# Softmax scores in two halves of the array, one ring of PSUM banks, and a reordered schedule, in a two-layer attention kernel

## The chip, the cores and the metric

The kernel runs on one core of a Trainium2 chip. Time is device microseconds of one execution of the program. Before the change three runs took 2159.2, 2167.35 and 2167.55 us, median 2167.35.

## What is computed

Sixteen batches of a 512 x 256 residual stream pass through two layers, in float32. Each part normalises its input, scales and shifts it by row, and adds its output times a gate.

```python
# layer 0, attention: 16 heads of 16, causal softmax
q, k, v = x @ Wq.T, x @ Wk.T, x @ Wv.T            # per head 512 x 16
scores = where(causal, q @ k.T * 16 ** -0.5, -inf)
out = softmax(scores) @ v @ Wo.T
# layer 0, ffn: gelu(x @ W1) @ W2, W1 and W2 composed of 32 chosen low-rank products
# layer 1, attention: 16 heads, causal linear attention with elu + 1
# layer 1, ffn: x @ W.T + b + a low-rank product
```

## The kernel before

The program is a row of stages, each over all 16 batches: set-up, softmax attention (names soft_), composition of weights (comp_), ffn, linear attention (lin_), last layer (out_). A stage is written out engine by engine. `bodies` calls each engine's `body(b)`; steady bodies are a loop of two.

**The softmax stage.** A body has eight stretches p, a stretch five slots u, 40 slots in all (slot = 5p + u). In stretch p the *natural* scores of heads pair p of batch b (`scores`, L646) are made: queries on the partitions, keys along the row, causal blocks only, five units of 512 columns, packed as one matmul (512), two (384 + 128) or two (256 + 256). VectorE reduces each to row maxima (`maxima`, L571; each reduction's result is written by a read instruction behind it). The maxima of a pair are transposed by TensorE ("mt", L684), negated and copied by ScalarE into mrow (L523), and a DMA issued by ScalarE (L527) writes them as an extra row of `pack`. Two stretches later the *turned* scores of the same pair (`scores_t`, L661) are made with that row, so that the maximum is already taken off; ScalarE takes exp (L498) into pT, POOL zeroes the triangle (L476), and from the fourth stretch on TensorE multiplies by v (`values`, L675, 32-column tiles, two stretches for a group of four heads) into the bank pv. ScalarE copies pv to oT after the exp of unit 0 in every even stretch (L513); the next group's values wait for that copy.

A float32 product is kept exact by splitting operands in a high and a low part. A head's operands lie in `pack` as 3 x 16 = 48 rows. Before, head i of a group has rows 0 to 47 or 48 to 95 of a plane of its own and the other 48 rows are zero, filled once by POOL (L441, L443); matmuls use 96 or 97 rows. SP refills pack group by group (`fill`, L414, 12 DMAs for a group).

**PSUM.** Eight banks: nat 0 to 2 in turn for natural units, st 0 and 1 in turn for turned ones, pv, and gen 0 and 1, which all other products share in the order of the list SHARED. An entry is (what, part, batch offset, slot): "qk" and "v" projections, "o" the output projection, "hT", "aT", "nrm" transpositions, "mt" the maxima. Bank j % 2 belongs to entry j, and TensorE waits until the entry two before has been read (`bank_free`). ACT_STEPS and DVE_STEPS say how many slots later ScalarE and VectorE take each result (`due`).

**The norm** (class Norm, all stages): VectorE makes mean and variance + eps (L190), POOL the power -1/2 (`rsqrt`, L194), VectorE then -mean x rstd (`shift_of_mean`, L198), ScalarE normalises with both (L212).

Of the kernel before, what the change touches and what calls it, by code (L numbers as in the profile page):

```python
# [36 lines left out]
MAX_ROW = 2 * ROWS  # L37
# [107 lines left out]
class Norm:  # L145


    def __init__(self, m, x_in, consts, scale, shift, copies):
# [7 lines left out]
        self.nmr = m.sb("ln_nmr", [P, T])  # L156
        self.n = m.sb("ln_n", [P, T, D])
# [23 lines left out]
    def variance(self, e, b):  # L181

        since(e, self.s["normed"], T * b)
        e.wait_ge(self.s["bn_done"], T * (b + 1))

        e.sem_inc(self.s["aggregating"], 1)
        for t in range(T):
            e.bn_aggr(self.mv[:, t, :], self.stats[:, t, :]).then_inc(self.s["mv_done"], 1)  # L188
        e.wait_ge(self.s["mv_done"], T * (b + 1))
        e.tensor_scalar(self.veps[:], self.mv[:, :, 1], LN_EPS, None, ALU.add).then_inc(self.s["veps_done"], 1)  # L190

    def rsqrt(self, e, b):
        e.wait_ge(self.s["veps_done"], b + 1)
        e.tensor_tensor(self.rstd[:], self.veps[:], self.k["minus_half"][:], ALU.pow).then_inc(self.s["rstd_done"], 1)  # L194

    def shift_of_mean(self, e, b):
        e.wait_ge(self.s["rstd_done"], b + 1)
        e.scalar_tensor_tensor(self.nmr[:], self.mv[:, :, 0], -1.0, self.rstd[:], ALU.mult,  # L198
                               ALU.mult).then_inc(self.s["nmr_done"], 1)

    def all_statistics(self, e, b):
# [3 lines left out]
        self.shift_of_mean(e, b)  # L205
# [79 lines left out]
def softmax_phase(nc, m, n, x_in, x_out, weights, norm, gates, consts):  # L285
# [3 lines left out]
    pack = m.sb("pack", [P, 2, HEADS, S], F32R)  # L289
# [6 lines left out]
    h = norm.h[0]  # L296
# [12 lines left out]
    nat = [m.ps(f"nat{i}") for i in range(3)]  # L309
    st = [m.ps(f"st{i}") for i in range(2)]  # L310
# [5 lines left out]
        o_ready qk_hi_done qk_lo_done v_done exp0_done exp1_done mrow_done pv_copied aT_hi_done aT_lo_done max_done  # L316
# [5 lines left out]
    SHARED = [("hT", 0, 1, 0), ("mt", 7, -1, 2), ("hT", 1, 1, 3), ("nrm", 1, -1, 5), ("mt", 0, 0, 7), ("qk", 0, 1, 8),  # L322
# [9 lines left out]
    ACT_STEPS = {"mt": (("mt", 0),), "hT": (("hT", 1),), "v": (("v", 1),), "aT": (("aT", 1),),  # L332
                 "qk": (("qk_hi", 1),)}
    DVE_STEPS = {"hT": (("hT", 1),), "nrm": (("nrm", 1),), "aT": (("aT", 2),), "o": (("o", 1),),
                 "qk": (("qk_lo", 1),)}
# [5 lines left out]
    def bank_of(j):  # L341
        return gen[j % 2]

    def bank_free(e, j, b):

        at, body = j - 2, b
        while True:
# [4 lines left out]
            what, part, off, _ = SHARED[at]  # L352
            if valid(body + off, n):
# [3 lines left out]
            at -= 2  # L357

    def nat_bank(i):

        return nat[i % 3 if i < 39 else 1]

    def nat_before(i):

        return {0: -4, 1: -1, 2: -2, 39: 37}.get(i, i - 3)

    def due(steps, b, slot_):

        for j, (what, part, off, at) in enumerate(SHARED):
            for step, later in steps.get(what, ()):  # L370
                bb = b + off - (at + later) // SLOTS
                if (at + later) % SLOTS == slot_ and valid(bb, n):
                    yield step, part, bb, bank_of(j)

    def exps_done(e, b, unit):

        for i in range(2):
            since(e, s[f"exp{i}_done"], 20 * b + (unit + 2 - i) // 2)

    def pair_of(b, p):  # L380

        return (b, p - 2) if p >= 2 else (b - 1, p + 6)
# [5 lines left out]
    def head(p, gi):  # L388
        return 2 * p + gi

    with nc.Block() as block:

        @block.sync
        def _(e):
# [4 lines left out]
            def fill(bt, G):  # L399
# [1451 lines left out]
```

## Time and profile before

| | |
|---|---|
| profiled execution | 2162.95 us |
| its span | 2161.2 us |
| granted TensorE clock, mean | 0.946 |
| TensorE busy | 88% |
| VectorE busy | 67% |
| ScalarE busy | 49% |
| POOL busy | 23% |

The rest of the 2162.95 us lies around the span. The softmax stage runs from about 37 to 910 us, the composition to 1070, the ffn to 1450, linear attention to 2000, the last layer to the end. Shares are averages over these stages; matmuls overlap, so that the start of one to the start of the next says what one costs. Their ends are modelled.

### The profile page before, as it was taken

Reading aid. Unit: us, or ns where it says so; the run is one execution under the profiler, and the core shown is the slowest. Engines: PE = TensorE matmul, PEld = TensorE weight load, DVE = VectorE, ACT = ScalarE, POOL = GpSimd, SP = SyncE. Lnnn points to the kernel's source line nnn. Section 1 sums busy time; section 2 is a strip of 40 time slices with the busy share of each in tenths; the row PEclk is TensorE's granted clock in tenths of the full one; section 3 lists DMA queues with packets and bytes.
Section 4 is the critical chain, followed back from the end, with each engine's and each line's share of the span. In section 5 each row is a group of like instructions: output and inputs, shape, how many; then the busy total and the mean of one; then the engine's idle time right before and its main releaser. Section 6 shows DMA issues by size and latency. Waiting matters only on the chain. (4 is left out here: it accounts for less than half of the span.)

```text
span 2161.2 us, 50791 instructions
## 1 busy us (share of the span) xinstructions
PE 1901.3 (88%) x16538; PEld 1542.8 (71%) x16538; DVE 1439.4 (67%) x4213; ACT 1066.0 (49%) x2001; POOL 502.1 (23%) x723
## 2 busy tenths in 40 slices
PE   5799999999999999759799999979989988899466
PEld 3567667667766676548699999967877877787366
DVE  5578777778787787535466666656665756566387
ACT  1466666666665665424333333325544544454265
POOL 3222222222222222200011111121222222222133
PEclk8799999999999999979899999989999999999698
DMA  3444444444444443258421111101212111111243
GB/s 104 86 88 94 92 95 96 91 96 94 97 92 92 89 85 82 60 143 201 134 69 39 58 39 39 39 30 34 65 34 65 41 57 35 64 56 46 105 146 116
DMA packets 81180, 172.32 MB, mean 80 GB/s; under 512 B 19341, under 2 KB 31078, under 8 KB 80742
## 3 DMA queue, kind: packets, MB, share of 16 engines
q1 hardware_dynamic: 78950, 169.41, 30.3%
q8 instruction: 109, 1.79, 0.4%
q10 hardware_dynamic: 2048, 0.53, 0.1%
q14 instruction: 73, 0.60, 0.1%
HBM read 85.39 MB, written 33.62 MB: 55 GB/s over the span
## 5 line engine op out<-in xcount | busy, mean ns | idle before, releaser
L571 DVE CUSTOM_DVE_ANT_0 soft_nat<-soft_nat,soft_neg_mask 128x512 f32<-128x512 f32 (+3 forms) x1024 | 479.5, 516 | 144.6 <-PE soft_nat L646 132.4
L498 ACT ACTIVATE soft_pT<-soft_st 128x512 f32<-128x512 f32 x640 | 375.1, 598 | 321.4 <-PE soft_st L661 319.0
L476 POOL TENSOR_SCALAR_AFFINE_SELECT soft_pT<-soft_pT 128x256 f32<-128x256 f32 (+1 forms) x384 | 177.0, 482 | 617.8 <-ACT soft_pT L498 576.0
L661 PE MATMUL soft_st<-soft_pack 97*128 97x512 f32 (+3 forms) x1024 | 291.4, 347 | 23.9 <-DMA soft_pack<-soft_mrow 22.1
L646 PE MATMUL soft_nat<-soft_pack 96*128 96x512 f32 (+3 forms) x1024 | 282.0, 337 | 12.6 <-DVE soft_mcol L571 8.8
L646 PEld LDWEIGHTS soft_nat<-soft_pack 96*128 96x128 f32 x1024 | 175.5, 193 | 58.2 <-issue 26.8
L661 PEld LDWEIGHTS soft_st<-soft_pack 97*128 97x128 f32 x1024 | 166.8, 192 | 48.5 <-DMA soft_pack<-soft_mrow 41.1
L1543 ACT ACTIVATE ffn_g<-ffn_up 128x512 f32<-128x512 f32 x128 | 76.5, 597 | 220.5 <-PE ffn_up L1590 219.6
L675 PE MATMUL soft_pv<-soft_pT,soft_vaug 128*32 128x512 f32 (+3 forms) x2048 | 166.8, 444 | 1.5 <-ACT soft_oT L513 1.5
L898 POOL TENSOR_SCALAR_AFFINE_SELECT lin_pT<-lin_pT 128x512 f32<-128x512 f32 x128 | 78.5, 634 | 338.5 <-ACT lin_pT L920 338.5
L989 DVE TENSOR_TENSOR lin_pT<-lin_st,lin_tri 128x512 f32<-128x512 f32 x128 | 82.3, 685 | 94.8 <-PE lin_st L1070 93.3
L571 DVE DVE_READ_ACCUMULATOR2_ANT soft_mcol<- 128x1 f32 x1024 | 145.0, 142 | 0.0
L1603 PE MATMUL ffn_down<-ffn_w_hi,ffn_g_hi 128*128 128x256 f32 x512 | 143.2, 280 | 0.0
L1603 PE MATMUL ffn_down<-ffn_w_lo,ffn_g_hi 128*128 128x256 f32 x512 | 143.0, 279 | 0.0
L1603 PE MATMUL ffn_down<-ffn_w_hi,ffn_g_lo 128*128 128x256 f32 x512 | 142.7, 279 | 0.0
L675 PEld LDWEIGHTS soft_pv<-soft_pT,soft_vaug 128*32 128x32 f32 x2048 | 54.1, 110 | 103.8 <-issue 99.9
L1567 DVE CAST ffn_g_hi<-ffn_g 128x512 fp32r<-128x512 f32 x128 | 58.8, 460 | 82.4 <-ACT ffn_g L1543 81.7
L1569 DVE TENSOR_TENSOR ffn_g_lo<-ffn_g,ffn_g_hi 128x512 fp32r<-128x512 f32 x128 | 103.2, 806 | 4.4
L1070 PE MATMUL lin_st<-lin_qT,lin_km 32*128 32x128 f32 x2048 | 82.2, 293 | 25.5 <-issue 25.5
L194 POOL TENSOR_TENSOR ffn_ln_rstd<-ffn_ln_veps,top_minus_half 128x4 f32<-128x4 f32 x16 | 16.3, 1016 | 376.2 <-DVE ffn_ln_veps L190 376.2
L1603 PEld LDWEIGHTS ffn_down<-ffn_w_hi,ffn_g_hi 128*128 128x128 f32 x512 | 96.4, 188 | 5.6
L1603 PEld LDWEIGHTS ffn_down<-ffn_w_lo,ffn_g_hi 128*128 128x128 f32 x512 | 96.1, 188 | 5.8
(235 smaller groups left out, 4360.8 us busy)
## 6 DMA issues: line engine op xcount, KB each, us to landing
soft_pack<-soft_split SPq DMA_DIRECT2D x768, 64.0 KB, 2.3
soft_ln_x<-in_x SPq DMA_DIRECT2D x16, 512.0 KB, 3.6
soft_xres<-in_x SPq DMA_DIRECT2D x16, 512.0 KB, 4.0
x_after<-soft_xres SPq DMA_DIRECT2D x16, 512.0 KB, 2.6
comp_raw<-in_b SPq DMA_DIRECT2D x32, 256.0 KB, 4.6
comp_raw<-in_a SPq DMA_DIRECT2D x32, 256.0 KB, 4.2
ffn_x<-x_after SPq DMA_DIRECT2D x16, 512.0 KB, 3.9
x_after<-ffn_x SPq DMA_DIRECT2D x16, 512.0 KB, 2.8
```

The lines of the kernel that those rows point to most:

```text
L476: e.affine_select(out=part, in_=part, pattern=[[0, part.shape[1]], [1, P]], compare_op=ALU.is_ge, fill=0.0, base=0, channel_multiplier=-1) ...
L498: e.activation(dst, bank[:], ACT.Exp, scale=float(HD) ** -0.5).then_inc(s[f"exp{i}_done"], 1)
L571: mm = e.tensor_tensor_reduce(bank[:, at:at + keys], bank[:, at:at + keys], neg_mask[:, S - keys:S], 1.0, LOWEST, ALU.add, ALU.max, cols[: ...
L646: mm = e.matmul(bank[:, at:at + keys], pack[0:MAX_ROW, 0, hd, P * t:P * t + P], pack[0:MAX_ROW, 1, hd, 0:keys], start=(i == 0), stop=True, ...
L661: mm = e.matmul(bank[:, at:at + S - P * t], pack[0:rows, 1, hd, P * t:P * t + P], pack[0:rows, 0, hd, P * t:S], start=True, stop=True, ski ...
L675: mm = e.matmul(pv[32 * hd:32 * hd + 32, P * j:S], vaug[par][:, j, 4 * G + hd, :], pT[G % 2][:, sl, at:at + S - P * j], start=(j == 0), st ...
L898: e.affine_select(out=rows, in_=rows, pattern=[[0, T], [1, P]], compare_op=ALU.is_ge, fill=0.0, base=0, channel_multiplier=-1).then_inc(s[ ...
L989: e.tensor_tensor(pT[part % 2][:, i, :].rearrange("p (t x) -> p t x", t=T), st[i][:].rearrange("p (t x) -> p t x", t=T), tri[:].rearrange( ...
L1070: mm = e.matmul(st[a][:, cols], km[rows, ev, c, cols], qT[rows, c, cols], start=True, stop=True, tile_position=(32 * a, 0), skip_group_che ...
L1543: e.activation(g32[:, j % 2, :], up[j % 2][:], ACT.Gelu_apprx_tanh).then_inc(s["gelu_done"], 1)
L1569: e.tensor_tensor(g[1][:, j % RING, :], g32[:, j % 2, :], g[0][:, j % RING, :].bitcast(F32), ALU.subtract).then_inc(s["g_lo_done"], 1)
L1603: mm = e.matmul(bank[:, t % 2 * D:(t % 2 + 1) * D], g[z][:, j % RING, t * P:(t + 1) * P], w2[a][:, j, :], start=(i == 0 and j == 0 and t % ...
```

## The change

- `pack` has half as many planes. A head lies in rows 0 to 48 or 64 to 112 of a plane it shares with another head (`region`); pairs p with p // 2 even lie in the lower half, the others in the upper one. Matmuls use 48 or 49 rows, without a tile position. POOL fills only rows 32 to 63 and 96 to 127 of the key planes with ones; nothing is zeroed.
- Natural and turned matmuls are issued alternately, by one function, in the order 0|0, 1|1, natural 2, then a visit to SHARED and the values, then turned 2, 3|3, 4|4 and another visit to SHARED.
- Five banks form one ring, each with one natural and one turned unit as its users.
- SHARED is written anew: a projection and the pair's own "mt" at each last slot, a transposition at each slot 5p + 2. One gen bank is for projections, one for transpositions and maxima. "v" and qk part 3 move from the batch before into the batch's own body; the norm's h has two copies for that. ScalarE takes its results in the slot they are made in, maxima first, and its exp of unit 2 behind them.
- The norm: VectorE writes -mean beside the variance, and POOL multiplies it by rstd right after making that.

```diff
     def variance(self, e, b):
...
+        e.tensor_scalar(self.minus_mean[:], self.mv[:, :, 0], -1.0, None, ALU.mult).then_inc(self.s["veps_done"], 1)
         e.tensor_scalar(self.veps[:], self.mv[:, :, 1], LN_EPS, None, ALU.add).then_inc(self.s["veps_done"], 1)
     def rsqrt(self, e, b):
-        e.wait_ge(self.s["veps_done"], b + 1)
+        e.wait_ge(self.s["veps_done"], 2 * (b + 1))
         e.tensor_tensor(self.rstd[:], self.veps[:], self.k["minus_half"][:], ALU.pow).then_inc(self.s["rstd_done"], 1)
-
-    def shift_of_mean(self, e, b):
         e.wait_ge(self.s["rstd_done"], b + 1)
-        e.scalar_tensor_tensor(self.nmr[:], self.mv[:, :, 0], -1.0, self.rstd[:], ALU.mult,
-                               ALU.mult).then_inc(self.s["nmr_done"], 1)
+        e.tensor_tensor(self.nmr[:], self.minus_mean[:], self.rstd[:], ALU.mult).then_inc(self.s["nmr_done"], 1)
...
-    pack = m.sb("pack", [P, 2, HEADS, S], F32R)
+    pack = m.sb("pack", [P, 2, HEADS // 2, S], F32R)
...
-    nat = [m.ps(f"nat{i}") for i in range(3)]
-    st = [m.ps(f"st{i}") for i in range(2)]
+    ring = [m.ps(f"ring{i}") for i in range(5)]
...
+    SHARED = [("nrm", 1, -1, 2, 1), ("qk", 3, 0, 4, 0), ("mt", 0, 0, 4, 1), ("hT", 0, 1, 7, 1), ("v", 0, 0, 9, 0),
+              ("mt", 1, 0, 9, 1), ("hT", 1, 1, 12, 1), ("v", 1, 0, 14, 0), ("mt", 2, 0, 14, 1), ("nrm", 2, -1, 17, 1),
+              ("qk", 0, 1, 19, 0), ("mt", 3, 0, 19, 1), ("nrm", 3, -1, 22, 1), ("qk", 1, 1, 24, 0), ("mt", 4, 0, 24, 1),
+              ("aT", 0, -1, 27, 1), ("qk", 2, 1, 29, 0), ("mt", 5, 0, 29, 1), ("aT", 1, -1, 32, 1), ("o", 0, -1, 34, 0),
+              ("mt", 6, 0, 34, 1), ("nrm", 0, 0, 37, 1), ("o", 1, -1, 39, 0), ("mt", 7, 0, 39, 1)]
...
+    ACT_STEPS = {"mt": (("mt", (0,) * 8),), "hT": (("hT", (0, 0)),), "v": (("v", (0, 0)),), "aT": (("aT", (0, 0)),),
+                 "qk": (("qk_hi", (0,) * 4),)}
+    DVE_STEPS = {"hT": (("hT", (2, 2)),), "nrm": (("nrm", (0,) * 4),), "aT": (("aT", (0, 0)),), "o": (("o", (3, 0)),),
+                 "qk": (("qk_lo", (3,) * 4),)}
...
+    USERS = ((("natural", 0), ("turned", 2)), (("turned", 0), ("natural", 3)), (("natural", 1), ("turned", 3)),
+             (("turned", 1), ("natural", 4)), (("natural", 2), ("turned", 4)))
...
+    def region(p, gi):
+        return TILE * (p // 2 % 2), HEADS4 * (p // 4) + 2 * (p % 2) + gi
...
-            for G in range(4):
-                heads = slice(HEADS4 * G, HEADS4 * G + HEADS4)
-                e.memset(pack[0:MAX_ROW, :, heads, :].bitcast(F32), 0.0).then_inc(s["pads_set"], 1)
-                e.wait_ge(s["pads_set"], 2 * G + 1)
-                e.memset(pack[MAX_ROW:P, 1, heads, :].bitcast(F32), 1.0).then_inc(s["pads_set"], 1)
-                e.wait_ge(s["pads_set"], 2 * G + 2)
+            for i in range(2):
+                top = TILE * i + TILE // 2
+                e.memset(pack[top:top + TILE // 2, 1].bitcast(F32), 1.0).then_inc(s["pads_set"], 1)
+                e.wait_ge(s["pads_set"], i + 1)
...
+            def scores(b, p, natural_u, turned_u):
...
+                for i in range(2):
+                    if i < len(natural):
+                        gi, t, at = natural[i]
+                        keys = P * (t + 1)
+                        top, hd = region(p, gi)
+                        rows = slice(top, top + ROWS)
+                        mm = e.matmul(ring_of["natural", natural_u][:, at:at + keys], pack[rows, 0, hd, P * t:P * t + P],
+                                      pack[rows, 1, hd, 0:keys], start=(i == 0), stop=True, skip_group_check=True)
...
+                    if i < len(turned):
+                        gi, t, at = turned[i]
+                        top, hd = region(q, gi)
+                        rows = slice(top, top + ROWS + 1)
...
+                        mm = e.matmul(ring_of["turned", turned_u][:, at:at + S - P * t], pack[rows, 1, hd, P * t:P * t + P],
+                                      pack[rows, 0, hd, P * t:S], start=True, stop=True, skip_group_check=True)
...
                 for p in range(8):
...
+                    scores(b, p, 0, 0)
+                    scores(b, p, 1, 1)
+                    scores(b, p, 2, None)
+                    visit(5 * p + 2)
+                    bg, G = group_of(b, p - p % 2)
+                    if valid(bg, n):
+                        values(bg, G, p % 2, par if p >= 4 else 1 - par)
+                    scores(b, p, None, 2)
+                    scores(b, p, 3, 3)
+                    scores(b, p, 4, 4)
+                    visit(5 * p + 4)
```

## Rows read from the trace of the kernel before

**Rows 1.** Windows: from:to, length, busy us (x instructions) of each engine, granted clock, DMA.
```profile
500.00:600.00 100.00, 95.18 (x710) 70.44 (x710) 79.35 (x308) 62.00 (x126) 27.55 (x53) 1.00 0.44 95
1200.00:1225.00 25.00, 25.00 (x164) 22.56 (x163) 16.50 (x34) 9.69 (x17) 3.74 (x3) 1.00 0.12 42
2100.00:2125.00 25.00, 19.65 (x123) 18.64 (x123) 20.46 (x54) 15.20 (x26) 8.22 (x7) 0.81 0.41 144
```
**Rows 2.** Timeline of POOL, softmax stage: start us, us, engine, line, operation.
```profile
99.52 1.01 POOL L194 TENSOR_TENSOR soft_ln_rstd<-soft_ln_veps,top_minus_half 128x4 f32<-128x4 f32 x1
...
669.66 1.02 POOL L194 TENSOR_TENSOR soft_ln_rstd<-soft_ln_veps,top_minus_half 128x4 f32<-128x4 f32 x1
```
**Rows 3.** Timeline of TensorE over one stretch (neighbours of one line merged).
```profile
501.96 0.60 PE L688 MATMUL soft_gen<-top_ident,soft_oT 128*128 128x128 f32 x4
502.31 0.48 PE L646 MATMUL soft_nat<-soft_pack 96*128 96x384 f32 x2
502.63 0.50 PE L661 MATMUL soft_st<-soft_pack 97*128 97x128 f32 x2
502.97 0.40 PE L646 MATMUL soft_nat<-soft_pack 96*128 96x512 f32 x1
...
503.43 0.27 PE L684 MATMUL soft_gen<-top_ident,soft_mcol 128*72 128x128 f32 x1
503.63 1.28 PE L675 MATMUL soft_pv<-soft_pT,soft_vaug 128*32 128x384 f32 x16
504.85 0.50 PE L646 MATMUL soft_nat<-soft_pack 96*128 96x384 f32 x2
...
506.95 0.41 PE L646 MATMUL soft_nat<-soft_pack 96*128 96x256 f32 x2
```
**Rows 4.** Timeline of weight loads, linear attention's scores in four 32-row tiles.
```profile
1605.11 0.98 PEld L1070 LDWEIGHTS lin_st<-lin_qT,lin_km 32*128 32x128 f32 x32 [0.17 <-issue]
```
**Rows 5.** Timeline of VectorE over the same stretch.
```profile
502.58 0.68 DVE L571 CUSTOM_DVE_ANT_0 soft_nat<-soft_nat,soft_neg_mask 128x512 f32<-128x512 f32 x1
...
503.18 0.60 DVE L571 CUSTOM_DVE_ANT_0 soft_nat<-soft_nat,soft_neg_mask 128x384 f32<-128x384 f32 x1
...
503.69 0.33 DVE L571 CUSTOM_DVE_ANT_0 soft_nat<-soft_nat,soft_neg_mask 128x128 f32<-128x128 f32 x1
...
507.54 0.43 DVE L571 CUSTOM_DVE_ANT_0 soft_nat<-soft_nat,soft_neg_mask 128x256 f32<-128x256 f32 x1 [1.12 <-PE soft_nat L646]
```
**Rows 6.** Timeline of ScalarE: the oT copy and its successor; a maxima copy and issue.
```profile
469.89 0.59 ACT L513 ACTIVATE soft_oT<-soft_pv 128x512 f32<-128x512 f32 x1
470.37 0.61 ACT L536 ACTIVATE soft_split<-soft_gen 128x512 fp32r<-128x512 f32 x1
...
802.71 0.25 ACT L523 ACTIVATE soft_mrow<-soft_gen 8x128 fp32r<-8x128 f32 x1
802.99 0.65 ACTq L527 DMA_DIRECT2D soft_pack<-soft_mrow  x1
803.68 0.60 ACT L498 ACTIVATE soft_pT<-soft_st 128x512 f32<-128x512 f32 x1 [0.72 <-PE soft_st L661]
```
**Rows 7.** Timelines of POOL, SP and TensorE at the softmax stage's start.
```profile
62.53 1.02 POOL L194 TENSOR_TENSOR soft_ln_rstd<-soft_ln_veps,top_minus_half 128x4 f32<-128x4 f32 x1
...
50.13 15.57 SPq L414 DMA_DIRECT2D soft_pack<-soft_split  x24
...
67.13 0.63 PE L646 MATMUL soft_nat<-soft_pack 96*128 96x512 f32 x1
```
**Rows 8.** Timeline of VectorE, TensorE and ScalarE in the last stage.
```profile
2081.54 1.22 DVE L198 SCALAR_TENSOR_TENSOR out_ln_nmr<-out_ln_mv,out_ln_rstd 128x4 f32<-128x4 f32 x1 [0.91 <-POOL out_ln_rstd L194]
2084.10 0.49 PE L1771 MATMUL out_out<-out_bias_rows,out_pick 128*128 128x512 f32 x1 [2.90 <-DVE out_ln_h_lo L238]
2091.27 0.50 PE L1771 MATMUL out_out<-out_bias_rows,out_pick 128*128 128x512 f32 x1 [1.16 <-DVE out_ln_h_lo L238]
...
2095.80 0.78 ACT L231 ACTIVATE out_ln_h_hi<-out_hT,top_mods 128x512 fp32r<-128x512 f32 x1
```

More of the change, by code:

```diff
@@ L351, in bank_free @@
                 return
-            what, part, off, _ = SHARED[at]
-            if valid(body + off, n):
+            what, part, off, _, bank = SHARED[at]
+            if bank == SHARED[j][4] and valid(body + off, n):
                 sem, per = READ[what]
@@ L356, in bank_free, with earlier, ring_free @@
                 return
[L357 to L365, printed above, removed]
+            at -= 1
+    USERS = ((("natural", 0), ("turned", 2)), (("turned", 0), ("natural", 3)), (("natural", 1), ("turned", 3)),
+             (("turned", 1), ("natural", 4)), (("natural", 2), ("turned", 4)))
+    ring_of = {user: ring[i] for i, users in enumerate(USERS) for user in users}
+    def earlier(b, p, pairs):
+        return (b, p - pairs) if p >= pairs else (b - 1, p - pairs + 8)
+    def ring_free(e, b, p, user):
+        first, second = next(users for users in USERS if user in users)
+        at = [(b, p, first)] if user == second else []
+        for back in (1, 2):
+            at += [(*earlier(b, p, back), second), (*earlier(b, p, back), first)]
+        for bb, pp, (kind, u) in at:
+            if kind == "natural" and valid(bb, n):
+                e.wait_ge(s["max_done"], 40 * bb + 5 * pp + u + 1)
+                return
+            bb, pp = earlier(bb, pp, 2) if kind == "turned" else (bb, pp)
+            if kind == "turned" and valid(bb, n):
+                e.wait_ge(s["exp_done"], 40 * bb + 5 * pp + u + 1)
+                return
     def due(steps, b, slot_):
-        for j, (what, part, off, at) in enumerate(SHARED):
+        for j, (what, part, off, at, _) in sorted(enumerate(SHARED), key=lambda entry: entry[1][0] != "mt"):
             for step, later in steps.get(what, ()):
-                bb = b + off - (at + later) // SLOTS
-                if (at + later) % SLOTS == slot_ and valid(bb, n):
+                bb = b + off - (at + later[part]) // SLOTS
+                if (at + later[part]) % SLOTS == slot_ and valid(bb, n):
                     yield step, part, bb, bank_of(j)
-    def exps_done(e, b, unit):
-        for i in range(2):
-            since(e, s[f"exp{i}_done"], 20 * b + (unit + 2 - i) // 2)
     def pair_of(b, p):
-        return (b, p - 2) if p >= 2 else (b - 1, p + 6)
+        return earlier(b, p, 2)
     def group_of(b, p):
         return (b, p // 2 - 2) if p >= 4 else (b - 1, p // 2 + 2)
-    def head(p, gi):
-        return 2 * p + gi
+    def region(p, gi):
+        return TILE * (p // 2 % 2), HEADS4 * (p // 4) + 2 * (p % 2) + gi
     with nc.Block() as block:
@@ L497, in exp_unit @@
                 dst = pT[q // 2 % 2][:, q % 2, 512 * u:512 * u + 512]
-                e.activation(dst, bank[:], ACT.Exp, scale=float(HD) ** -0.5).then_inc(s[f"exp{i}_done"], 1)
+                e.activation(dst, ring_of["turned", u][:], ACT.Exp, scale=float(HD) ** -0.5).then_inc(s["exp_done"], 1)
             def body(b, par, half_b):
@@ L564, in maxima @@
                 e.sem_inc(s["reducing"], 1)
[L565 removed]
+                bank, cols = ring_of["natural", u], mcol[:, p % 2, :]
                 g = u // 2
@@ L631, in _ @@
         def _(e):
-            def packed(b, p, u):
-                if p % 2 == 0 and u == 0:
-                    e.wait_ge(s[f"packed{p // 2}"], PACKED * (b + 1))
-            def scores(b, p, u):
-                packed(b, p, u)
-                since(e, s["max_done"], 40 * b + nat_before(5 * p + u) + 1)
-                bank = nat_bank(5 * p + u)
-                h0, h1 = head(p, 0), head(p, 1)
-                parts = [[(h0, 3, 0)], [(h0, 2, 0), (h0, 0, 384)], [(h1, 3, 0)], [(h1, 2, 0), (h1, 0, 384)],
-                         [(h0, 1, 0), (h1, 1, 256)]][u]
-                for i, (hd, t, at) in enumerate(parts):
-                    keys = P * (t + 1)
-                    mm = e.matmul(bank[:, at:at + keys], pack[0:MAX_ROW, 0, hd, P * t:P * t + P],
-                                  pack[0:MAX_ROW, 1, hd, 0:keys], start=(i == 0), stop=True, skip_group_check=True)
-                mm.then_inc(s["nat_ready"], 1)
@@ L679, in values, with shared @@
                     mm.then_inc(s["pv_ready"], 1)
-            def shared(what, part, bb, bank):
+            def shared(what, part, bb, bank, h):
                 if what == "mt":
```

102 lines of the change are left out of this document (42 added, 60 removed), and 4 rows, old and new, of the table SHARED.

## The prediction, made before the result was known

> **What bounds the kernel now.** I read the windows first, then the timelines of TensorE, VectorE and ScalarE over one stretch, then the waits of the stages that the edits to the norm touch.
>
> The softmax stage is about 870 of the 2161 us. In its middle TensorE is busy 95% at full clock, VectorE 79%, ScalarE 62% [rows 1]. Eleven bodies (one batch each) lie between two rsqrt of the norm: 669.66 - 99.52 = 570.14 us, so 51.83 us a body and 6.48 us a stretch of two heads [rows 2]. One stretch on TensorE [rows 3]: a unit of one 512-column matmul takes 0.23 us (natural and turned from 502.97 to 503.43), a unit of 384 and 128 columns 0.34 (502.63 to 502.97), two of 256 about 0.23. Both kinds of scores have three cheap and two dear units: 6 x 0.235 + 4 x 0.34 = 2.77 us. A group of four transpositions takes 0.35, that of the maxima 0.20 with what follows it, the values 1.22 (503.63 to 504.85), a projection 6 x 0.235 = 1.41. Sum 5.95; the other 0.53 us of 6.48 is waits. So TensorE bounds this stage; VectorE has some 4.9 us of work in each stretch.
>
> **Halves of the array.** The change gives a head 48 (49) rows in one half, and issues natural scores of one pair and turned scores of another alternately, always in opposite halves. What the trace has of this kind is lin_st, with 32 rows: 32 weight loads of 128 columns in 0.98 us [rows 4], one every (0.98 - 0.19) / 31 = 0.026 us, though each lasts 0.19. Row tiles thus run beside one another, loads too. I take two halves as fully parallel: units 0|0, 1|1 and natural 2 take 0.235 + 0.34 + 0.235 = 0.81 us (part A), turned 2 with natural 3, then 3|4 again 0.81 (part D). 1.62 for 2.77: 1.15 us less. The other bound is no gain.
>
> **Mode changes.** Full rows to column tiles: transposition of the maxima to values 0.20 us, where four transpositions take 0.35, 0.09 each [rows 3]: 0.11 for the change. A stretch had two; after it has five (A, transpositions, values, D, projection, A), 0.33 more. Bounds: zero, and 0.3 each, which is 0.6 us more a stretch where TensorE leads.
> The Trainium skill, TensorEngine Tiling (Array Packing), Tiling Modes, says that changing the mode, not merely the tile, drains TensorE; it speaks against this change, and the 0.11 us agrees. Without that rule the sum would be 0.33 us a stretch lower on TensorE alone.
>
> TensorE after, waiting for nothing: A 0.81, transpositions 0.35, values 1.11, D 0.81, projection 1.41, maxima 0.09, five changes 0.55: 5.13 us.
>
> **VectorE's loop.** The transposition of the maxima now stands at the end of its own stretch, so TensorE waits there for VectorE's last unit, and VectorE then waits for the next stretch's first. Reductions follow one another by 0.60 (512), 0.51 (384) and 0.25 us (128); a 256, of 0.43 with its overlap, I take at 0.38, midway between its neighbours; the start after TensorE's end is 507.54 - 507.36 = 0.18 [rows 3, 5]. With T the start of a stretch: first reduction at T+0.58, three units 0.60 + 0.74 + 0.60, free at T+2.52. If values wait for nothing D starts at 0.81 + 0.35 + 1.11 + 3 x 0.11 = T+2.60, natural 3 can be reduced 0.65 later, T+3.25. Two units and their read take 1.64, semaphore 0.1, transposition and change 0.20: the next T is 1.94 after VectorE starts unit 3. Small steps lie between (subtracts of 512 elements 0.6, statistics 0.35, reciprocal and product 0.6). Odd stretches: 1: 5.24; 3: 5.81, with 0.4 left over from stretch 2's split; 5: 5.84, for the low part of aT comes after ScalarE's; 7: 5.66.
>
> **ScalarE's chain.** This is what I think limits the gain. The copy of the negative maxima (0.25) and the DMA issued behind it (0.65) stand first in ScalarE's order at the end of a stretch, and the next instruction starts no earlier than the issue's end (803.68 after 803.64; of some 110 issues none had one earlier) [rows 6]. From T: copy at T+0.11, issue done at 1.07 with its gaps, projection copy 0.49, exp 0.49, oT 0.60: T+2.65. In even stretches the values write pv only once oT has copied it; TensorE would be there at 1.38, now starts them at 2.7, and D at 3.92. Before, the maxima stood two units later, clear of this. Stretch 0 (no projection copy, but its transpositions also wait for oT): 6.48; stretch 2: 3.92 + 0.65 + 1.94 = 6.51; stretch 4 (transpositions wait as well, 0.46): 6.97; stretch 6, with normalise steps and aT before VectorE's subtract: 7.20. Body: 5.24 + 5.81 + 5.84 + 5.66 + 6.48 + 6.51 + 6.97 + 7.20 = 49.7 us, for 51.8. Over 16 bodies: -34 us.
>
> **Clock.** TensorE will be busy some 83% instead of 95%. Rows on both sides: 95% at 1.00, 79% at 0.81 [rows 1], the latter with pauses of 1 to 3 us. I take 0.97. TensorE's own pieces on the loop are 3.55 us in an odd stretch and 2.05 in an even one, 22.4 a body; x 0.031 = 0.7, x 16 = +11. Bounds: nothing, and 0.81, +84.
>
> **Start.** POOL's fills of pack lasted until VectorE's norm step could be served at 62.53; the projection qk 3 and all behind it waited, and the first natural scores ran at 67.13 [rows 7]. The fills shrink from eight to two, and VectorE no longer waits for POOL. Then the first group's 12 DMAs lead: SP starts at 50.13, 12 of its 24 take 7.8, landing 2.3 (the page's median): 60.2. That is 7 us less. Bounds 0 and 10. The other moves past SP's queue cost nothing: a fill of 7.8 + 2.3 us now has 13 slots, some 15 us, from its last input to its first use; if qk 3 came 5 us late that cover is gone. The maxima's DMA has a whole stretch, so the small waits of turned unit 0 go. The ring of five banks: every bank is needed again at least 1 us after its reader ends, in the timetable above, so 0; a miss would show as a wait of scores for exp or maxima.
>
> **The norm elsewhere.** VectorE writes -mean (0.17 us), POOL multiplies it by rstd, nobody waits for POOL on VectorE. In the ffn stage TensorE is 100% busy [rows 1], so 0; in the linear one I take 0 too, for there the step is four slots behind POOL's. In the last stage it pays: every 7.2 us (2084.10 to 2091.27) VectorE waits 0.91 us for rstd and then takes 1.22 for a 128x4 product, while POOL adds [rows 8], and only then makes the low parts that TensorE waits for. Without that the loop is TensorE's start 2091.27, ScalarE's last modulate ending 2096.58, a subtract of 0.69 and 0.1: 2097.4, 6.1 us. I take 0.85 us x 15 = -13; bounds 0 (ScalarE's or POOL's own order steps in) and -20.
>
> **Sum** against the profiled execution, 2162.95 us (span 2161.2 and 1.75 around it; the median of three is 2167.35): -34 + 11 - 7 - 13 = -43, 2120 us.
>
> **Rivals.**
> 1. Forecast, ScalarE's chain holds the values in even stretches: 2120, own range 2085 to 2155. Chance 0.50.
> 2. It doesn't hold them: the oT copy gets through early, and even stretches look like odd ones. 8 x 5.64 = 45.1, -107 + 11 - 20: 2047. For it: ScalarE is only 62% busy. Against: program order, and the DMA issue of 0.65 us. 0.17.
> 3. The change doesn't do what it says: the two halves run one after the other (no tile position is written for these matmuls). A and D take 1.39 each: odd stretches 6.3, even ones 7.0, 7.0, 7.5, 7.2, body 53.9, +34 - 20: 2177. For it: no 64-row tile in this trace. Against: rows 4. 0.12.
> 4. The slower side: the clock. At every transposition of the maxima and before every even stretch's values TensorE stops, 0.3 to 1.3 us, and the granted clock falls to the 0.81 of rows 1. 22.4 x (1/0.81 - 1) = 5.3 us a body, -34 + 84 - 20: 2193. It decides from a clock of about 0.87 down. Against: no stop in the timetable above is longer than 1.3 us, where the last stage's reach 2.9 (its waits in rows 8). 0.15.
> The Trainium skill, TensorE: Matmul & The Clock Gate, "A second HAM failure mode: psum-queue depth-cycling", tells of a kernel that cycles PSUM banks and whose short idles between groups of matmuls made the clock swing. By that rule this change would come out as rival 4; of rows 1 only the last stage's window is below full clock.
> Something else, either side: 0.06.
>
> **Chances and range.** A measurement here tells 0.5% (11 us) from no change. Faster: 0.48 of case 1, 0.17, and 0.06 of the rest, 0.71. Same: 0.13, mostly rivals 3 and 4 at part strength. Slower: 0.16. Range 2047 to 2185: it leaves out half of rival 4 and the far side of rival 2.
>
> **What would show it.** Right: natural and turned matmuls starting within 0.05 us of each other; a body of 49 to 50.5 us between two rsqrt; even stretches about 1 us longer, with the values' wait ended by the oT copy; a VectorE wait for natural unit 0 in every stretch; clock above 0.95; a last-stage loop near 6.1 to 6.4 us; first natural scores near 60 us. Wrong: values that wait for nothing (rival 2), pairs at 0.46 us (rival 3), a clock in the eighties (rival 4), or scores that wait for exp, a ring too tight, which I cost at nothing.

## The result, and the profile after

The changed kernel takes 2196.09 us in the median of four runs (2191.72 to 2198.96) against 2163.27: a ratio of 1.0154, interval 1.0123 to 1.0184. The forecast was 2120 us, faster. It is slower, and above the range; rival 4, the clock, named 2193 us and the right engine. In every set below the ratio is of fast runs; one run of e1 (2300.74 us) and one of e4 (2245.34 us), in a slow state with a lower granted clock, are outside it.

By stages, from the matmuls in the traces: the last one of the softmax stage ends at 981.5 us for 922.9, 58.6 us later; from there to the end of the ffn's last one it is 521.4 for 517.5; the linear stage takes, from its first matmul to the end of its last, 547.8 for 564.9, 17 us less with its code unchanged but for the norm; the last stage 120.4 for 129.9.

Windows of the changed kernel, columns as in [rows 1]: the softmax stage's middle; two neighbouring stretches of it, 7 and then 0; and two of its longest stretches, a 0 and a 4 of other bodies.
```profile
100.00:820.00 720.00, 625.84 (x4681) 402.63 (x4679) 521.26 (x2015) 413.60 (x844) 195.52 (x356) 0.91 0.43 88
446.84:452.79 5.95, 5.60 (x51) 3.88 (x50) 5.14 (x20) 3.60 (x8) 1.78 (x5) 1.00 0.63 102
452.79:461.30 8.51, 7.13 (x44) 3.99 (x44) 4.74 (x19) 3.42 (x7) 2.22 (x4) 0.80 0.27 79
508.09:518.56 10.47, 9.20 (x43) 5.52 (x44) 4.35 (x18) 3.18 (x7) 2.22 (x4) 0.58 0.25 64
367.47:378.55 11.08, 9.07 (x45) 5.47 (x45) 5.56 (x25) 3.91 (x8) 2.55 (x5) 0.60 0.33 56
```
TensorE is busy 87%, its clock 0.91. Stretch 7 is 5.95 us long at full clock; stretch 0 is 8.51 at 0.80.

Timeline of TensorE in the changed kernel: first stretch 7, from 455.18 stretch 0, at 483.01 the stop of stretch 4, at 497.79 that of stretch 6.
```profile
446.84 0.50 PE L655 MATMUL soft_ring<-soft_pack 48*128 48x512 f32 x1
446.85 0.50 PE L667 MATMUL soft_ring<-soft_pack 49*128 49x512 f32 x1
447.18 0.34 PE L655 MATMUL soft_ring<-soft_pack 48*128 48x384 f32 x1
447.18 0.34 PE L667 MATMUL soft_ring<-soft_pack 49*128 49x384 f32 x1
...
447.80 0.66 PE L695 MATMUL soft_gen<-top_ident,soft_oT 128*128 128x128 f32 x4
448.38 1.28 PE L682 MATMUL soft_pv<-soft_pT,soft_vaug 128*32 128x384 f32 x16
449.60 0.50 PE L667 MATMUL soft_ring<-soft_pack 49*128 49x512 f32 x1
...
455.18 1.09 PE L695 MATMUL soft_gen<-top_ident,soft_oT 128*128 128x128 f32 x4 [1.38 <-ACT soft_oT L516]
456.20 2.36 PE L682 MATMUL soft_pv<-soft_pT,soft_vaug 128*32 128x512 f32 x16
458.49 0.50 PE L667 MATMUL soft_ring<-soft_pack 49*128 49x512 f32 x1
...
483.01 1.09 PE L695 MATMUL soft_gen<-top_ident,soft_oT 128*128 128x128 f32 x4 [2.01 <-ACT soft_oT L516]
...
497.79 1.28 PE L682 MATMUL soft_pv<-soft_pT,soft_vaug 128*32 128x512 f32 x16 [1.35 <-ACT soft_oT L516]
```
Natural and turned matmuls start 0.00 to 0.01 us apart in stretch 7: the halves run side by side, as forecast from [rows 4]. (In even stretches the turned ones start 0.06 to 0.3 us behind.) Units 0 to 2 take 0.96 us (446.84 to 447.80). The transpositions take 0.58 us, the values 1.22 in stretch 7. In stretch 0 TensorE stands 1.38 us for oT, and what follows takes 1.02 and 2.29 us: near the rate of half the clock. Scores take full-rate time again at 458.49. In stretch 4 it stands 2.01 us, and the same happens. In stretch 6 it stands 1.35 us, and the values take 1.21 us (497.79 to 499.00), at full clock; stretch 2, with a stop of 1.25, is like it. So the length of the stop alone doesn't tell whether the clock falls.

Timeline of ScalarE in the changed kernel, stretch 0, which starts at 452.79.
```profile
452.89 0.27 ACT L526 ACTIVATE soft_mrow<-soft_gen 8x128 fp32r<-8x128 f32 x1 [1.18 <-PE soft_gen L691]
453.19 0.64 ACTq L531 DMA_DIRECT2D soft_pack<-soft_mrow  x1
453.95 0.60 ACT L501 ACTIVATE soft_pT<-soft_ring 128x512 f32<-128x512 f32 x1 [0.79 <-PE soft_ring L667]
454.45 0.59 ACT L516 ACTIVATE soft_oT<-soft_pv 128x512 f32<-128x512 f32 x1
```
It is the chain of the forecast: maxima, DMA issue, exp, oT, which ends at 455.04.

The norm's power on POOL in the changed kernel gives the body [rows 2]: 659.56, 714.52, and the next at 772.20.
```profile
659.56 1.02 POOL L196 TENSOR_TENSOR soft_ln_rstd<-soft_ln_veps,top_minus_half 128x4 f32<-128x4 f32 x1
714.52 1.02 POOL L196 TENSOR_TENSOR soft_ln_rstd<-soft_ln_veps,top_minus_half 128x4 f32<-128x4 f32 x1
772.20 1.02 POOL L196 TENSOR_TENSOR soft_ln_rstd<-soft_ln_veps,top_minus_half 128x4 f32<-128x4 f32 x1
```
55.0 and 57.7 us by turns, where before it was 51.1 and 52.5 to 53.1. The loop holds two bodies, so every second distance has a turn of it. Before, the turn is most of the difference: stretch 0 behind it takes 6.8 us for 5.2, at full clock. In the changed kernel the 2.7 us are something else: of two bodies, one has a stretch in which the clock stays at its lower level for longer, stretch 0 with 10.47 us at 0.58 or stretch 4 with 11.08 at 0.60 (the last two windows above), while the body that starts behind the turn at 398.02 takes 54.8 us, no more than the one from 452.79 without a turn (55.3). With every body written out (e14) most bodies take 54.6 to 54.9 us, so the turns bring the longer stretches about; how isn't shown. The other stretches of a body: odd ones 5.9 (6.3 the last one before a turn), stretches 2 and 6 6.9, stretch 0 8.51, stretch 4 8.93.

### The profile page after: what moved, and what is told of

Same layout as the page of the kernel before. It is cut to its first block and busy times, and to the rows that moved or that the text cites. A ratio compares the mean times of both kernels' runs of the same rounds, so it can differ in the third digit from the quotient of the medians.

```text
span 2196.5 us, 50572 instructions
## 1 busy us (share of the span) xinstructions
PE 1877.9 (85%) x16538; PEld 1460.4 (66%) x16538; DVE 1427.5 (65%) x4213; ACT 1063.5 (48%) x2001; POOL 513.2 (23%) x781
## 3 DMA queue, kind: packets, MB, share of 16 engines
q1 hardware_dynamic: 78950, 169.41, 31.1%
## 5 line engine op out<-in xcount | busy, mean ns | idle before, releaser
L577 DVE CUSTOM_DVE_ANT_0 soft_ring<-soft_ring,soft_neg_mask 128x512 f32<-128x512 f32 (+3 forms) x1024 | 471.9, 524 | 231.2 <-PE soft_ring L655 215.8
L501 ACT ACTIVATE soft_pT<-soft_ring 128x512 f32<-128x512 f32 x640 | 351.1, 601 | 182.0 <-PE soft_ring L667 181.6
L480 POOL TENSOR_SCALAR_AFFINE_SELECT soft_pT<-soft_pT 128x256 f32<-128x256 f32 (+1 forms) x384 | 184.6, 508 | 671.6 <-ACT soft_pT L501 671.6
L655 PE MATMUL soft_ring<-soft_pack 48*128 48x512 f32 (+3 forms) x1024 | 246.2, 361 | 9.6 <-DMA soft_pack<-soft_split 8.1
L667 PE MATMUL soft_ring<-soft_pack 49*128 49x512 f32 (+3 forms) x1024 | 234.5, 349 | 1.1 <-DVE soft_mcol L577 1.0
L682 PE MATMUL soft_pv<-soft_pT,soft_vaug 128*32 128x512 f32 (+3 forms) x2048 | 198.9, 514 | 41.2 <-ACT soft_oT L516 41.1
L667 PEld LDWEIGHTS soft_ring<-soft_pack 49*128 49x128 f32 x1024 | 167.4, 194 | 46.8 <-issue 26.5
L655 PEld LDWEIGHTS soft_ring<-soft_pack 48*128 48x128 f32 x1024 | 169.5, 195 | 33.8 <-issue 16.1
L682 PEld LDWEIGHTS soft_pv<-soft_pT,soft_vaug 128*32 128x32 f32 x2048 | 61.5, 122 | 154.9 <-issue 144.4
L526 ACT ACTIVATE soft_mrow<-soft_gen 8x128 fp32r<-8x128 f32 x128 | 34.1, 267 | 137.5 <-PE soft_gen L691 137.4
```

Of the source, the lines that this page charges most:

```text
L480: e.affine_select(out=part, in_=part, pattern=[[0, part.shape[1]], [1, P]], compare_op=ALU.is_ge, fill=0.0, base=0, channel_multiplier=-1) ...
L501: e.activation(dst, ring_of["turned", u][:], ACT.Exp, scale=float(HD) ** -0.5).then_inc(s["exp_done"], 1)
L577: mm = e.tensor_tensor_reduce(bank[:, at:at + keys], bank[:, at:at + keys], neg_mask[:, S - keys:S], 1.0, LOWEST, ALU.add, ALU.max, cols[: ...
L655: mm = e.matmul(ring_of["natural", natural_u][:, at:at + keys], pack[rows, 0, hd, P * t:P * t + P], pack[rows, 1, hd, 0:keys], start=(i == ...
L667: mm = e.matmul(ring_of["turned", turned_u][:, at:at + S - P * t], pack[rows, 1, hd, P * t:P * t + P], pack[rows, 0, hd, P * t:S], start=T ...
L682: mm = e.matmul(pv[32 * hd:32 * hd + 32, P * j:S], vaug[par][:, j, 4 * G + hd, :], pT[G % 2][:, sl, at:at + S - P * j], start=(j == 0), st ...
```

## Experiments

Ratios are to the kernel before, with 95% intervals; each set ran on one chip with it.

**e1: the oT copy early.** ScalarE copies pv at the end of the odd stretch.
```diff
-                        if p % 2 == 0 and u == 0:
-                            bg, G = group_of(b, p)
-                            bg, G = (bg, G - 1) if G else (bg - 1, 3)
+                        if p % 2 == 1 and u == 4:
+                            bg, G = group_of(b, p - 1)
```


> The changed kernel with one edit on ScalarE: the copy of pv to oT leaves its place behind the first exp of an even stretch and goes to the end of the odd stretch before, ahead of the maxima's copy and DMA issue. Theory A (ScalarE's order holds the values and, through the idle it makes, the clock): the values start some 1.5 us into every stretch instead of 2.9 to 4.0 us into even ones, the granted clock of stretches 0 and 4 comes back from 0.8 to 1.0, even stretches fall from 6.9 and 8.7 us to about 6.0, a body from 56.3 us to 48 to 49.5, the whole to about 2080 us. Rival B (the turn between TensorE and VectorE at the end of each stretch is what costs, and the wait for oT is only where it shows): a body stays above 54 us, the whole above 2170 us.

2087.24 us, 0.9682 (0.9637 to 0.9727). One window of e1, softmax stage:
```profile
100.00:820.00 720.00, 667.03 (x5381) 440.27 (x5383) 590.72 (x2309) 473.33 (x966) 225.20 (x408) 0.98 0.49 99
```
Bodies are 47.7 and 50.8 us; without a turn, values start 1.53 us into every stretch and even stretches take 5.55 to 6.5 us; behind a turn stretch 0 takes 7.8 to 8.5, at 0.82 to 0.92. The stage's clock is 0.98. One copy moved ahead of the maxima's copy, the DMA issue and an exp is worth 109 us. Theory A stands, B falls.

**e2: TensorE busy while it waits.** Nothing else is changed.
```diff
                 if what == "nrm":
+                    for _ in range({1: 5, 3: 8}.get(part, 0)):
+                        e.matmul(bank[:], wt[0][:, 0, 0, 0:P], wt[0][:, 0].rearrange("p c n -> p (c n)"), start=True,
+                                 stop=True, skip_group_check=True)
                     e.wait_ge(s["pv_copied"], 4 * bb + part + 1)
```


> The changed kernel with TensorE kept busy while it waits for oT in stretches 0 and 4: five and eight extra matmuls of 512 columns into the free bank of the transpositions, ahead of the wait; their results are overwritten. The waits stay as they are. Theory A (half of the loss in these two stretches is the clock): the values of stretches 0 and 4 take 1.1 us again instead of 2.1 to 2.3, the granted clock there goes to 0.95 or more, a body loses about 2.5 us, the whole falls by about 40 us to some 2155 us. Rival (the clock costs nothing on the loop, since VectorE sets the pace): unchanged, 2190 us or more.

2169.49 us, 1.0047 (1.0019 to 1.0074), 27 us below the change. Timeline of TensorE in e2: the values of a stretch 2, then stretch 4, from the extra matmuls on:
```profile
450.51 2.36 PE L682 MATMUL soft_pv<-soft_pT,soft_vaug 128*32 128x512 f32 x16 [1.25 <-ACT soft_oT L516]
...
463.01 2.12 PE L694 MATMUL soft_gen<-soft_w_hi 128*128 128x512 f32 x8
465.00 0.66 PE L698 MATMUL soft_gen<-top_ident,soft_oT 128*128 128x128 f32 x4
465.58 1.28 PE L682 MATMUL soft_pv<-soft_pT,soft_vaug 128*32 128x512 f32 x16
466.80 0.49 PE L667 MATMUL soft_ring<-soft_pack 49*128 49x512 f32 x1
```
The work starts as late as before, 2.93 us into the stretch for 3.02, but the transpositions take 0.58 and the values 1.22. This stretch is 7.53 us for 8.93: its clock cost 1.4. Stretch 0 is 6.90 for 8.51: 1.6. The stage's clock is 0.97 for 0.91. Less than the 40 us expected came back, for in six of the eleven bodies between 220 and 812 us it was now stretch 2 whose values ran slow (2.0 to 2.3 us), and in two stretch 6, behind the same stops of 1.2 to 1.35 us that cost them nothing in the changed kernel.

**e3: the norm's edit alone**, in the kernel before (the diff of the change's class Norm).

> The kernel before with the norm's edit alone (minus the mean on VectorE, the product with rstd on POOL). If the 17 us and 9.5 us by which the linear and the last stage are shorter after the change come from this edit, and 7 us at the start too: about 2135 us. Rival: only the last stage's loop (7.2 to about 6.4 us) is from the edit and the linear stage's difference is from elsewhere: about 2150 us.

2156.26 us, 0.9989 (0.9969 to 1.0009): within 0.5%. The last stage takes 121.6 us for 129.9, close to the changed kernel (120.4), and its loop of TensorE 6.88 for 7.23; the linear stage takes 569.5, not 548. So the edit is worth 8 us in the last stage; that it shortens the linear one falls, and nothing came at the start.

**e4: pairs in the same half** in four of eight stretches.
```diff
-        return TILE * (p // 2 % 2), HEADS4 * (p // 4) + 2 * (p % 2) + gi
+        return TILE * (p // 4), 2 * (p % 4) + gi
```


> The changed kernel with the heads laid out otherwise: pairs 0 to 3 in the lower half, 4 to 7 in the upper, so that natural and turned matmuls of stretches 2, 3, 6 and 7 lie in the same half and those of 0, 1, 4 and 5 still in opposite ones. Theory A (opposite halves run side by side, and that is what the halves bring): in the four stretches units 0 to 2 take 1.4 us instead of 0.95, 3 and 4 as much more, each of these stretches is 0.4 to 0.9 us longer, a body 2.5 us, the whole about 2235 us. Rival (the issue alone, or VectorE's pace, sets it): the same 2196 us within 0.5%.

2224.44 us, 1.0351 (1.0289 to 1.0413). Timeline of TensorE in e4: stretch 2, both kinds in one half, then from 493.97 a stretch 4.
```profile
450.53 0.49 PE L655 MATMUL soft_ring<-soft_pack 48*128 48x512 f32 x1
450.86 0.39 PE L667 MATMUL soft_ring<-soft_pack 49*128 49x512 f32 x1
451.10 0.34 PE L655 MATMUL soft_ring<-soft_pack 48*128 48x384 f32 x1
...
452.00 0.66 PE L725 MATMUL soft_gen<-top_ident,soft_on 128*128 128x128 f32 x4
...
493.97 0.63 PE L695 MATMUL soft_gen<-top_ident,soft_oT 128*128 128x128 f32 x4 [2.00 <-ACT soft_oT L516]
494.53 1.28 PE L682 MATMUL soft_pv<-soft_pT,soft_vaug 128*32 128x512 f32 x16
495.74 0.50 PE L667 MATMUL soft_ring<-soft_pack 49*128 49x512 f32 x1
```
Natural and turned now start 0.17 to 0.33 us apart, and units 0 to 2 take 1.47 us for 0.96; those stretches are 0.4 to 0.5 us longer, not up to 0.9. Side by side is real, and worth 0.5 us for each three units. That the whole time fits the 2235 us expected is luck. In nearly all bodies stretches 0 and 4 keep the full clock (6.97 us for 8.51, 7.60 for 8.93), behind stops as long as before (1.39 and 2.00 us), and a body without a turn takes 54.2 us, 1 us less than in the changed kernel. What makes the profiled run longer is a few bodies at the lower clock: the one from 344.77 takes 62.8 us, with a stretch 7 of 11.69 us at 0.50. Why the clock holds in the one and falls in the other isn't shown.

**e5, e8: loops of four bodies**, in e1 and in the kernel before; the body is called four times a pass, for 3 passes.
```diff
-    pairs = max(0, (n - 2 - ahead) // 2)
+    pairs = max(0, (n - 2 - ahead) // 4)
```


> e1_oT_early with loops of four bodies in place of two in every stage, so three turns of each loop and not six. Theory C (the turn of a loop costs by itself: 2.7 us in the softmax stage, 4 to 6 in the linear one, less elsewhere): three turns fewer give 8 us and 15 us, and a few in the other stages, about 2062 us for 2087. Rival (the extra time of every second body is work that falls there, like loads and stores of the stream): unchanged, 2087 us within 0.5%.

2070.46 us, 0.9558 (0.9524 to 0.9592), 17 us below e1, for 25 expected. In the profiles all of it comes from the linear stage (527.9 us for 541.9). The softmax stage ends 7 us later (876.8 for 870.1): its two turns now cost some 8 us each, bodies of 55.3 and 55.6 us between 47.3, for 3 us in e1; a stretch 7 of 9.8 us ahead of the turn, and a stretch 0 of 9.75 at a clock of 0.51 behind it.

> The kernel before with loops of four bodies. Theory C: a turn costs 1.6 us in its softmax stage and 8.6 in its linear one, so three fewer of each give 5 and 26 us, about 2130 us for 2160. If a turn cost the same there as after the change (4 to 6 us in the linear stage), 2140. Rival: unchanged.

2132.68 us, 0.9849 (0.9814 to 0.9883), 30 us less. In the steady linear stage only the bodies with a turn are longer than 31.2 us. Theory C stands there; that each turn has its own fixed price, in the softmax stage, falls with e5.

**e6, e7: the maxima transposed later** (behind units 0 and 1 of the next stretch; e7 with loops of four as well).
```diff
                     scores(b, p, 1, 1)
+                    visit(5 * p + 1)
                     scores(b, p, 2, None)
-                    visit(5 * p + 2)
...
                         values(bg, G, p % 2, par if p >= 4 else 1 - par)
+                    visit(5 * p + 2)
```


> e1_oT_early with the transposition of a pair's maxima moved behind units 0 and 1 of the next stretch, the other transpositions behind the values, and VectorE's steps on them after its last unit. Theory D (with the oT copy out of the way, the turn between TensorE and VectorE at each stretch's end sets the pace: TensorE waits for the last maxima and VectorE for the next scores): stretches fall from 5.55 to 6.5 us to 5.2 to 5.7 us, a body from 48 to about 44, the whole to about 2030 us. Rival (VectorE's and ScalarE's amount of work sets it already): within 1% of 2087 us.

2115.00 us, 0.9774 (0.9740 to 0.9808): slower than e1. Theory D falls. A body without a turn is 47.5 us, as in e1 (47.7): in most stretches TensorE has no idle time, and they take 5.66 to 5.8 us, with one mode change more. The rest of the difference lies at the turns, in the softmax stage (18 us) and the linear one (556.1 us for 541.9).

> Both edits of e5_four_bodies and e6_maxima_later. If they are independent, the sum of the two gains: about 2005 us. If the turns of the loops only cost where TensorE and VectorE wait for one another, less than the sum.

2071.42 us, 0.9573 (0.9540 to 0.9606): e5 again. With few turns the two orders are equal.

**e9: the halves alone**, in the kernel before, with its order, banks and norm.
```diff
-        return 2 * p + gi
+        return TILE * (p // 2 % 2), HEADS4 * (p // 4) + 2 * (p % 2) + gi
```


> The kernel before with the halves of the array alone: heads packed in rows 0 to 48 and 64 to 112, POOL's two fills, and the old order, banks, loops and norm. Natural and turned units of a slot follow one another and lie in opposite halves. Theory E: five units pair up, up to 1.4 us less a stretch, but the shared products stand in some three places of a stretch, so that the mode changes rise from two to nearly seven at 0.15 to 0.2 us: net about half a microsecond less a stretch, 7 us less at the start, 2100 to 2140 us. Rival (the pairs need the new order and the ring of five banks to overlap at all): 2150 us or more.

2196.75 us, 1.0167 (1.0108 to 1.0226), as slow as the change. Three lines of the waits of e9 in the softmax stage (us in total, times, longest), and its window:
```profile
PEld soft_nat L644 <- DVE soft_mcol L569: 51.1, 113, 1.7
PE soft_st L659 <- DMA soft_pack<-soft_mrow: 25.9, 40, 1.2
PE soft_nat L644 <- DVE soft_mcol L569: 13.9, 33, 1.4
100.00:820.00 720.00, 665.63 (x4831) 390.94 (x4823) 541.60 (x2071) 426.47 (x868) 189.54 (x352) 0.92 0.42 89
```
The pairs overlap here too (0.00 to 0.01 us apart), but TensorE then waits for VectorE's maxima and for the DMA of the maxima's row, and the clock falls to 0.92: stretches 1, 3 and 5 often take 8.2, 8.2 and 9.1 us at 0.8, for 6.5, 6.6 and 8.2 at full clock. Theory E falls: faster scores bring nothing unless the order around them is made for it.

**e11, e12: the DMA issued later**, behind the oT copy; e12 has the copy early as well.
```diff
                                 e.activation(oT[:, G % 2, :], pv[:], ACT.Copy).then_inc(s["pv_copied"], 1)
+                        if u == 0:
+                            bb, part = (b, p - 1) if p else (b - 1, 7)
...
+                                e.dma_start(row.bitcast(F32).rearrange("o g (t q) -> o (g t) q", q=P),
+                                            mrow[:, part % 2, :].bitcast(F32)).then_inc(s[f"maxima_in{part % 2}"], 16)
```


> The changed kernel with ScalarE's issue of the maxima's DMA moved behind the oT copy (in odd stretches behind the first exp); the copy of the maxima stays where it was, and the oT copy is still behind the first exp. Theory A: the chain to the oT copy is 0.65 us shorter, so the values' wait of 1.3 to 2 us in even stretches is, 2.6 us a body, and the clock of stretches 0 and 4 comes back in part, another 1 to 2 us: 2130 to 2155 us. Rival (the issue doesn't hold up ScalarE's own instructions): unchanged, 2196 us.

2108.79 us, 0.9747 (0.9711 to 0.9784): 87 us less, twice what was expected. Timelines of e11: ScalarE at the start of a stretch 2, then TensorE in a stretch 0 and in a stretch 4.
```profile
529.10 0.27 ACT L534 ACTIVATE soft_mrow<-soft_gen 8x128 fp32r<-8x128 f32 x1 [1.15 <-PE soft_gen L694]
529.27 0.57 ACT L549 ACTIVATE soft_vaug<-soft_gen 128x512 f32<-128x512 f32 x1
529.69 0.64 ACTq L523 DMA_DIRECT2D soft_pack<-soft_mrow  x1
529.75 0.57 ACT L501 ACTIVATE soft_pT<-soft_ring 128x512 f32<-128x512 f32 x1
...
517.13 0.63 PE L698 MATMUL soft_gen<-top_ident,soft_oT 128*128 128x128 f32 x4 [0.94 <-ACT soft_oT L516]
517.69 2.12 PE L685 MATMUL soft_pv<-soft_pT,soft_vaug 128*32 128x512 f32 x16
...
542.93 0.63 PE L698 MATMUL soft_gen<-top_ident,soft_oT 128*128 128x128 f32 x4 [1.04 <-ACT soft_oT L516]
543.49 1.28 PE L685 MATMUL soft_pv<-soft_pT,soft_vaug 128*32 128x512 f32 x16
```
In stretches 2, 4 and 6 what waits for oT now starts 0.9 to 1 us earlier, not 0.65: exp and copy run while the issue is under way. In stretch 0 it is 0.46. In this stretch 4 TensorE waits 1.04 us where it waited 2.01, and the values take 1.21 us: the clock is kept, and the stretch is 6.62 us for 8.93. In stretch 0 the stop is 0.75 to 0.95 us, and yet in about half the bodies the values behind it still take 2.0 to 2.2 us, as at 517.69.

> Both edits on ScalarE: oT copied at the end of the odd stretch and the DMA issued later. With oT out of the way nothing on the loop waits for ScalarE any more, so by theory A this is e1_oT_early again, 2087 us within 0.5%. If ScalarE's work still held exp and so the ring, it would be 1% faster or more.

2076.88 us, 0.9599 (0.9572 to 0.9627): 10 us below e1, as much as 0.5%. Bodies are 47.2 and 49.0 us for 47.7 and 50.8: some 0.5 us in every body, and another 1.3 in each one with a turn.

**e10, e13, e14, e15: no loops**, every body written out (`pairs = 0`): in e1, in the kernel before, in the changed one, in e12.

> e1_oT_early with every stage's bodies written out, no loop left. Theory C (a turn costs, not the work of that body): six turns fewer than e1, so twice what three fewer gave (17 us): about 2053 us. Rival (what a turn costs is the fetching of instructions, which longer code needs too): no better than the 2070 us of e5_four_bodies.

2044.78 us, 0.9459 (0.9431 to 0.9487): 8 us less than expected and 26 below e5, so the rival falls.

> The kernel before with every stage written out, no loop. A turn costs 1.6 us in its softmax stage, 8.6 in its linear one and little elsewhere, six of each: about 2100 us for 2162. Rival (only part of the second body's extra time is the turn): 2130 us or more.

2095.00 us, 0.9685 (0.9663 to 0.9707): near the 2100 expected; the rival falls.

> The changed kernel with no loop, to be set against e13_before_no_loop: the change without the turns of the loops. Theory: the softmax body is 55.0 us against 51.1, so +62 us there; the linear stages then are equal, where with loops the changed kernel was 17 us shorter; the last stage 6 to 9 us shorter: about 2155 us, 2.5% above the kernel before without loops. Rival (the loops' turns made the loss): equal to it within 0.5%.

2162.43 us, 0.9993 (0.9978 to 1.0008). Against e13 that is 2162.43 / 2095.00 = 1.032: without turns the change costs 67 us. The softmax stage ends at 973.9 us for 905.0; the linear stages take 519.6 and 520.2; the last ones 119.3 and 124.1. So the loops' turns made the change look 34 us better than it is: 16 to 17 us in the linear stage, which it didn't touch, some 10 in the softmax stage, where the turns cost 18 us before and 8 after, and 5 in the last.

> The changed kernel with the oT copy early, the DMA issue later and no loop: e10_no_loop with the edit that gave e12 10 us over e1. Three of those 10 came with the turns; about 2038 us.

2040.32 us, 0.9423 (0.9405 to 0.9441), as expected (2038): the fastest, 5.8% below the kernel before. With the loops kept, e12's 4.0% is what two moves on ScalarE make of the change.

## Why the prediction was wrong, step by step

- **Halves side by side**: right (0.00 to 0.01 us apart in odd stretches, up to 0.3 in even ones, where 0.05 was forecast; e4).
- **ScalarE's chain holds the values in even stretches**: right in place and size. oT's copy ends 2.25 us into stretch 0; the forecast had 2.15.
- **The clock behind that wait**: the step that failed. I took a mean clock of 0.97 and spread it over the body, 0.7 us of it. The trace has full clock in six stretches and the lower level for the transpositions and values of stretches 0 and 4. Those are 8.51 and 8.93 us, forecast 6.48 and 6.97: +4.0 us a body. e2 takes the idle away but leaves the wait, and gives back 1.6 and 1.4 of it: 3.0 us are the clock, and the other 1.0 is wait and mode changes. I had this as rival 4 with 0.15, and set against it that no stop was longer than 1.3 us. My own timetable had stretch 4's transpositions at 2.7 us, 1.8 after units 0 to 2 end; and the argument itself doesn't hold, for the same stops go with full clock in one run and with half in another (e2, e4), and shorter ones of 0.75 to 0.95 us cost it too (e11).
- **Mode changes**: mis-sized. 0.11 us was forecast, from the transposition of the maxima. The trace of the kernel before has a dearer one, at the softmax stage's end:
```profile
909.54 0.66 PE L688 MATMUL soft_gen<-top_ident,soft_oT 128*128 128x128 f32 x4
910.13 1.28 PE L675 MATMUL soft_pv<-soft_pT,soft_vaug 128*32 128x384 f32 x16
```
Four transpositions ahead of the values take 0.59 us, where ahead of full-row scores they take 0.35 [rows 3]: 0.24 for the change. After the change it is the same 0.58. Units 0 to 2 take 0.96 with the change for 0.92. Odd stretches are 5.93 for 5.64, +1.15 us a body; that mode changes are all of this isn't shown. The Trainium skill (TensorEngine Tiling (Array Packing), Tiling Modes) says that a change of mode drains TensorE, and the trace agrees: 0.59 us for 0.35.
- **Stretches 2 and 6**: 6.88 and 6.95 for 6.51 and 7.20, +0.1.
- **Loop turns, and stretches in which the clock stays low for longer**: not in the sum. Over eleven bodies they add 1.4 us to each. Written out (e14) the same eleven take 55.7 us each, 0.6 less.
- Sum: 49.7 + 1.15 + 0.1 + 1.0 + 3.0 + 1.4 = 56.3 us; the trace has (714.52 - 94.78) / 11 = 56.3. The last term is what was left over, so this sum is no check of the others.
- **Rival 4's 2193 us** lies near 2196 in part by luck: it charges the clock 5.3 us a body, where regular bodies show 3.0, has nothing for dearer mode changes or turns, and takes off 20 us at the start and in the last stage, where some 11 came.
- **Start**: forecast 7 us less. POOL's second power in the stage comes at 51.20 for 62.53, but SP starts the first group's DMAs at 56.25 for 50.13, and the first natural scores run at 65.96 for 67.13. The next bodies are longer than the steady ones, and the fourth power stands at 154.65 for 148.83.
- **Last stage**: right in mechanism, mis-sized: VectorE no longer waits, and the loop is 6.88 us, forecast 6.35. The stage gave 9.5 us, forecast 13.
- **Ring and DMA waits at nothing**: right; in the stage's middle the trace's waits name neither scores that wait for exp nor a wait for the maxima's DMA. The one ring wait they name, of turned scores for a bank that VectorE still reads, is 15.6 us in 720.
- **Linear stage at nothing**: wrong by 17 us, but by no edit of the norm (e3). Its steady bodies without a turn take 31.1 us in every kernel here. With a turn they took 38.7 to 40.0 before and 34.8 to 37.2 after; without loops both stages take 520 us. Why a turn costs less in the one program than in the other isn't settled: e9, with the old order, has 566.8 us like the kernel before, e6 556.1. That it depends on where the code lies was not tried.

TensorE: Matmul & The Clock Gate of the Trainium skill ("A second HAM failure mode: psum-queue depth-cycling") was the better guide: short idles between groups of matmuls, and a swinging clock. The trace agrees: 0.80 in stretch 0, 1.00 in stretch 7.

## What to carry to other kernels

Making the bounding engine faster moves its idle time, and here the idle then slowed it: when a forecast leaves TensorE a stop in each period, give the work behind the stop its own two prices, full and half clock, stretch by stretch, and not a mean. Don't argue the risk away by the length of the stop: here stops of 0.75 us cost the clock in some bodies, and stops of 2.0 us did not in another kernel. Look in the other engines' order for small instructions that stand ahead of one that the fast engine waits for; a DMA issue right behind a wait for one's own copy is the worst of them. Compare kernels without loops, or count turns, before a difference in an untouched stage is given to an edit.

## What the runs showed of the hardware

- A DMA issue of 0.64 us on ScalarE's queue delays the engine where it has nothing queued ahead of the issue. Behind a wait for the maxima's copy ScalarE stands 0.8 to 0.9 us (453.16 to 453.95 in the changed kernel); with the issue behind exp the two run side by side (issue at 529.69, exp at 529.75 in e11), and what waits for ScalarE starts 0.9 to 1 us earlier in three of four stretches.
- The same stop of TensorE can go with either clock level: 2.00 us with full clock in e4 and 2.01 with half in the changed kernel; 1.25 us in stretch 2 with full clock in the changed kernel and with half in e2; 0.94 us with half in e11.
- Four transpositions take 0.35 us ahead of full-row scores and 0.59 ahead of values in 32-column tiles.
- The turn of a loop costs 1.6 us in the softmax stage of the kernel before, and 3 to 9 in the linear one of the kernels with loops of two bodies; in the changed softmax stage most of what it brings is time at the lower clock. Written out, the kernel before is 69 us (3.2%) faster.
